# Mean folded into the covariance, shift folded into the similarity banks, ACT square roots and a new written order in a two-layer attention and expert kernel

## The edit

1. *Start.* PE runs 3 products on zeros (`dc`) before the first load lands; ACT calls a tanh at once; POOL's clearing of `Y` moves behind the first `cw_psum` and is written as 2048 four-byte elements; the first projections wait for each batch's copy instead of all four. DVE clears a larger key tile `kq` (8 tiles, in the memory of `probs`) and `xnb`, 4 memsets become 6. One more load (`bv1`, 128 x 1).
2. *Block 1.* Only the key half of `ctx_kv`'s bias is added, by a 128-row product with a row of `dc`; the value half moves to the copy of `attT` (L569). Four `ctx_kv` instead of six stand ahead of the correlation. DVE and ACT read the correlation from PSUM, the copy `corr` is gone. `cross` is written out: products that need no `qf[1]` come first; the second pass runs in two halves of the batches, each with its own signal. `ctx_keys` no longer waits for transposes; the `beta` product on PE is gone. In ACT's queue `ctx_values(3)` and `ctx_out(1)` stand ahead of the copy of `wf`.
3. *Statistics.* The norm signals per tile; 5 tiles are scaled by DVE, 3 by ACT. Roots are ACT `Sqrt` calls, with a reciprocal and one Newton step on DVE. `xn` gets a 129th column of ones, so the covariance product brings the mean, and the `w_q` product brings `w_q . mean`, as 129th columns; the 8 + 16 products of one column are gone; 6 banks of 3 blocks replace 4 of 4. The keys are scaled in two halves.
4. *Similarity.* POOL multiplies keys and `beta` (`kb`, 128x512, after `wc_ready`); PE starts each similarity bank with `ones . kb` and adds `x . M`; DVE's two copies are plain. Four such starts and three `down_all` stand ahead of `M`; three gelus ahead of its copy. The softmaxes follow gelu 7.
5. *ORDER.* All four lists are written anew with the same words. Table loads by `table` fall from 25 to 22 in it (counted from the ACT list). On DVE, `weight3.0` and `best3.1` move ahead of `norms30.0`.

The diff, cut to its core:

```diff
-        G_BANK = [6 + n % 2 if n < EH else 4 + n % 4 for n in range(2 * EH)]
+        G_BANK = [4 + n % 4 for n in range(2 * EH)]
...
+            g.wait_ge(sem("wc_ready"), 1)
+            g.tensor_tensor(kb..., ld["keysT"][:, :, :], ld["beta"]..., ALU.mult).then_inc(sem("kb_ready"), 1)
+            g.wait_ge(sem("cw_psum"), 1)
+            g.memset(Y...bitcast(F32), 0.0).then_inc(sem("Y_clear"), 1)
...
+            act.activation(scr[:, :], tg[:, 0:1], ACT.Sqrt, scale=0.0).then_inc(sem("scr_used"), 1)
+            def root(w, k, signal, ready):
+                act.wait_ge(sem(signal), 1)
+                act.activation(w[:, 1, 0:k], w[:, 0, 0:k], ACT.Sqrt).then_inc(sem(ready), 1)
...
-            for n in range(EH):
-                gelu(n)
-                if n in (1, 3, 5, 7):
-                    similar(2 + n // 2)
-            similar(6)
-            similar(7)
-            for n in range(EH, EH + 3):
+            for n in range(EARLY - 1):
                 gelu(n)
+            act.wait_ge(sem("M_psum"), 1)
+            copy(M[:, :], ps[:, 7, :], "M_ready")
+            similar(2)
+            similar(3)
+            gelu(EARLY - 1)
+            for n in range(EARLY, EH):
+                similar(n)
+                gelu(n)
             soft(0, 0)
             soft(0, 1)
-            for n in range(EH + 3, 2 * EH):
+            for n in range(EH, 2 * EH):
                 gelu(n)
...
+            def rsqrt_act(w, src, k, signal, ready):
+                v.tensor_scalar(x, src, EPS, None, ALU.add).then_inc(sem(signal), 1)
+                v.wait_ge(sem(ready), 1)
+                link(v.reciprocal(y, y))
+                link(v.scalar_tensor_tensor(u, y, -0.5, y, ALU.mult, ALU.mult))
+                link(v.tensor_tensor(u, u, x, ALU.mult))
+                link(v.scalar_tensor_tensor(y, u, 1.5, y, ALU.add, ALU.mult))
...
-            v.wait_ge(sem("mq_psum"), 1)
-            link(v.tensor_copy(var[:, 2, :], ps[:, 5, 0:16]))
-            for k in range(4):
-                v.wait_ge(sem("cw_psum"), k + 1)
+            for k, bank in enumerate(CW_BANK):
+                v.wait_ge(sem("cw_psum"), k + 1)
+                v.tensor_copy(var[:, 2, c0:c0 + m], cw[:, :, D])
+                link(v.tensor_tensor(w, cw[:, :, 0:D], ld["w_qT"][:, c0:c0 + m, :], ALU.mult))
+                i = v.tensor_reduce(var[:, 3, c0:c0 + m], w, AX, ALU.add)
...
+            for n in range(WARM):
+                i = mm(ps[:, 7, 0:384], dc[:, 0, :], dc[:, 0:3, :].rearrange("p a c -> p (a c)"))
...
-                bias(o, BKV1, 256).then_inc(sem("v_psum"), 1)
+                mm(o[:, 0:P], ones[:, 0:P], dc[:, 3, :], False, True).then_inc(sem("v_psum"), 1)
...
+            for n, t in enumerate((0, 1, 5, 2, 6, 3, 7, 4)):
+                i = mm(ps[:, 4, 0:D + 1], xn[:, t, 0:D], xn[:, t, :], n == 0, n == NT - 1)
...
+            for t in range(4):
+                shifted(t)
+            for n in range(3):
+                down_all(n)
             for c in range(16):
+                if c % 8 == 0:
+                    pe.wait_ge(sem("keyS_ready"), c // 8 + 1)
+                i = mm(ps[:, 7, c * NK:c * NK + NK], w_qT[:, c, :], keyS[:, c, :])
...
+            down_all(3)
             for t in range(4, NT):
+                shifted(t)
                 similar(t)
+                down_all(t)
```

More of the change, by code:

```diff
@@ L287, in program @@
             ["ctx", "dft"], ["x", "wkv0T", "wq0T", "rows", "ident", "ones"],
-            ["idft", "wo0T", "gates", "gamma", "beta", "pos", "bo", "tri", "io9", "io16", "Wkv1"],
+            ["idft", "wo0T", "gates", "gamma", "beta", "pos", "bo", "tri", "io9", "io16", "Wkv1", "bv1"],
             ["w_q", "w_qT", "keysT", "downT"],
@@ L441, in _ @@
             act.wait_ge(sem("consts"), 1)
-            for k in range(3):
-                ctx_values(k)
-            act.wait_ge(sem("corr_psum"), 1)
-            copy(corr[0:64, :], ps[0:64, 4, 0:L], "corr_ready", 1.0 / DK)
+            ctx_values(0)
+            ctx_values(1)
+            act.wait_ge(sem("corr_max"), 1)
+            act.activation(ew[0:64, :], ps[0:64, 4, 0:L], ACT.Exp, bias=sm[0:64, 8:9],
+                           scale=1.0 / DK).then_inc(sem("ew_ready"), 1)
+            ctx_values(2)
             ctx_out(0)
-            act.wait_ge(sem("corr_max"), 1)
-            act.activation(ew[0:64, :], corr[0:64, :], ACT.Exp, bias=sm[0:64, 8:9]).then_inc(sem("ew_ready"), 1)
+            act.wait_ge(sem("wcT_psum"), 1)
+            copy(wcT[:, :, :].rearrange("p a c -> p (a c)"), ps[:, 5, 0:128], "wcT_ready")
             ctx_values(3)
             ctx_out(1)
-            act.wait_ge(sem("wcT_psum"), 1)
-            copy(wcT[:, :, :].rearrange("p a c -> p (a c)"), ps[:, 5, 0:128], "wcT_ready")
             act.wait_ge(sem("wf_psum"), 1)
@@ L475, in _ @@
                            bias=mneg).then_inc(sem("xcT_ready"), 1)
-            act.wait_ge(sem("M_psum"), 1)
-            copy(M[:, :], ps[:, 5, :], "M_ready")
-            held = ["exp", 0]
+            root(var, 16, "cw_var", "cw_root")
+            held = ["sqrt", 0]
             def table(name, func):
@@ L568, in attend @@
                 act.wait_ge(sem("attT_psum"), b + 1)
-                copy(attT[:, :], ps[:, 2, 0:256], "attT_ready")
+                act.activation(attT[:, :], ps[:, 2, 0:256], ACT.Identity,
+                               bias=ld["bv1"][:, 0:1]).then_inc(sem("attT_ready"), 1)
             def turn_3(b, _):
@@ L1182, in _ @@
             i.then_inc(sem("cov_psum"), 1)
             for t in range(NT):
[L1184 to L1187 removed]
+                i = pe.transpose(ps[:, 2 + t // 4, (t % 4) * P:(t % 4) * P + P], xn[:, t, 0:D], ident[:, :])
             i.then_inc(sem("xn1T_psum"), 1)
+            loaded(pe, 3)
@@ L1195, in _ @@
                     i.then_inc(sem("cw_psum"), 1)
[L1196 to L1199 removed]
             def down_all(n):
[L1203 to L1208 removed]
+                if n < 3:
+                    pe.wait_ge(sem("cw_used"), 3 + n)
+                elif n >= 4:
@@ L1228, in _ @@
                 similar(t)
-            for n in range(EH):
-                down_all(n)
+            down_all(3)
             for t in range(4, NT):
+                shifted(t)
                 similar(t)
+                down_all(t)
             for n in range(EH, 2 * EH):
```

382 lines of the change are left out of this document (198 added, 184 removed).

## The program it belongs to

```python
# block 1: auto-correlation attention, 16 heads of width 8 (k, v from ctx_1024)
corr = irfft(rfft(q) * conj(rfft(k))).mean(-1)        # per batch and head, 256 lags
weights, delays = top_k(corr, 5);  w = softmax(weights)
out = sum over the 5 delays of w * roll(v, delay);    x = x + tanh(g) * (out @ Wo.T + bo)
# block 2: product keys, 1024 experts
xn = layernorm(x);  q = xn @ w_q                       # 2048 columns
q = (q - mean(q)) * rsqrt(var(q) + 1e-5) * gamma + beta    # mean, var over all 1024 tokens
sim = q . keys                                         # 2 x 8 heads x 32 keys, top 8 each, paired, top 8 of 64
h = softmax(scores) * gelu_tanh(xn . down_embed[idx]); x = x + tanh(g) * (h . up_embed[idx])
# block 3: rotary attention of x on ctx_1024, 16 heads;  block 4: router and 8 gated experts
```

## Baseline

| what | us |
|---|---|
| median of 3 timed runs | 505.21 (504.6 to 512.22) |
| the profiled execution, its own time | 505.15 |
| its span, first to last instruction | 503.3 |
| busy in the span: PE, DVE, ACT, POOL | 406.4, 330.2, 203.1, 125.9 |

### One profiled run, no edit

How to read it: one execution, slowest core, us unless ns; L and a number is a source line. 1 busy time by engine, 2 the same in 40 slices (tenths; PEclk the granted TensorE clock), 3 DMA queues, 4 the chain that set the end, 5 groups by cost and what they waited for, 6 DMA issues and landing times. The chain is left out here.

```text
span 503.3 us, 8166 instructions
## 1 busy us (share of the span) xinstructions
PE 406.4 (81%) x2882; PEld 301.6 (60%) x2882; DVE 330.2 (66%) x1259; ACT 203.1 (40%) x435; POOL 125.9 (25%) x216
## 2 busy tenths in 40 slices
PE   5999754799324444788599999999999999998996
PEld 2756654633124433556367686787777876776885
DVE  5856434195899999999989985889724545112511
ACT  1343310134421001054143873328663358876652
POOL 4000000011130243002415025333205442334453
PEclk9978877599755755559659999989899999999999
DMA  7910000000300000000000000000000000000000
GB/s 231 404 73 0 1 0 2 0 1 1 109 2 0 2 1 0 1 1 2 0 2 0 2 2 1 1 0 1 12 1 2 1 1 12 1 1 0 10 3 12
DMA packets 5469, 11.31 MB, mean 22 GB/s; under 512 B 1859, under 2 KB 4035, under 8 KB 4932
## 3 DMA queue, kind: packets, MB, share of 16 engines
q1 hardware_dynamic: 5428, 10.79, 6.1%
HBM read 10.26 MB, written 0.52 MB: 21 GB/s over the span
## 5 line engine op out<-in xcount | busy, mean ns | idle before, releaser
L371 POOL TENSOR_TENSOR Sb<-Sb 112x256 f32<-112x256 f32 x64 | 50.2, 789 | 98.3 <-ACT Sb L599 96.7
L402 ACT ACTIVATE Sb<-ps 112x256 f32<-112x256 f32 (+2 forms) x90 | 40.3, 450 | 62.7 <-PE ps L1068 51.8
L1068 PE MATMUL ps<-Y,Xb 128*128 128x32 f16 x512 | 40.0, 250 | 21.6 <-DVE Xb L897 17.9
L1068 PEld LDWEIGHTS ps<-Y,Xb 128*128 128x128 f16 x512 | 36.7, 164 | 30.4 <-DVE Xb L897 22.1
L1068 PE MATMUL ps<-dnb,Sb 112*128 112x128 f32 x384 | 50.4, 282 | 2.8 <-ACT Sb L402 1.2
L1068 PEld LDWEIGHTS ps<-dnb,Sb 112*128 112x128 f32 x384 | 47.6, 195 | 8.0 <-issue 5.1
L1068 PE MATMUL ps<-ctxTb,sb_guT 128*112 128x256 f32 x192 | 51.1, 404 | 0.4 <-ACT Sb L599 0.4
L1040 DVE SCALAR_TENSOR_TENSOR xnb<-ps,score,xnb 128x128 f32<-128x128 f32 x56 | 17.0, 344 | 49.5 <-PE ps L1068 49.4
L1068 PE MATMUL ps<-Xb,sb_guT 128*112 128x256 f32 x192 | 47.3, 387 | 0.7 <-ACT Sb L599 0.7
L344 POOL TENSOR_SCALAR tixf<-tix 128x64 f32<-128x64 uint32 x8 | 7.1, 883 | 162.7 <-DVE tix L810 162.7
L980 DVE TENSOR_REDUCE mx<-ps 128x8 f32<-128x2048 f32 x16 | 36.6, 2287 | 11.3 <-PE ps L1068 11.1
(11 more groups left out here) (240 smaller groups left out, 717.6 us busy)
## 6 DMA issues: line engine op xcount, KB each, us to landing
sb_guT<-in_guT SPq DMA_DIRECT2D x1, 2688.0 KB
dnb<-in_dn SPq DMA_DIRECT2D x1, 1344.0 KB
simb<-in_w_q SPq DMA_DIRECT2D x1, 1024.0 KB, 5.3
simb<-in_w_qT SPq DMA_DIRECT2D x1, 1024.0 KB, 7.4
Gb<-in_ctx SPq DMA_DIRECT2D x1, 512.0 KB, 3.8
Gb<-in_dft SPq DMA_DIRECT2D x1, 512.0 KB, 4.6
sb_x<-in_x SPq DMA_DIRECT2D x1, 512.0 KB
sb_downT<-in_downT SPq DMA_DIRECT2D x1, 512.0 KB, 8.4
```

The source lines that it names most:

```text
L371: g.tensor_tensor(av[:, m % 6, :], av[:, m % 6, :], up[m % 3], ALU.mult).then_inc(sem("av_ready"), 1)
L402: act.activation(dst, src, ACT.Copy, scale=scale).then_inc(sem(s), 1)
L1068: return pe.matmul(o, l, r, start=start, stop=stop)
```

## Forecast, written ahead of the run

A chain across PE, ACT and DVE was taken to bound the head, then DVE, then PE from 258.9 us. Nine head terms (-32.7) and the new order (+1.5) took 505.15 to 474.0 us, range 462 to 487.

## On the chip

Change in run time: -4.4%.

The changed kernel takes 482.81 us (median of 4 runs, 480.11 to 485.59) against 504.99 us before in the same comparison: a ratio of 0.956, 95% interval 0.951 to 0.961. That is faster by 22 us, inside the forecast range, and 8.8 us above the forecast of 474.0. The profiled execution took 483.82 us, its span is 482.0. Now and then an execution runs some per cent longer as a whole, at a lower granted clock; ratios and intervals leave such runs out, so a ratio need not be the quotient of the two medians beside it.

What follows compares the result with a forecast made beforehand.

Steps and rivals of the forecast that it cites:

- the forecast's own last test: Sign against the whole forecast: head shorter by 30 us but the end not, so the stretch behind the codes has grown.
- term 10: New order of the queues, behind the codes: work ahead of `norms30.0` costs, fewer waits save; +1.5 us, bounds -5 to +6.
- Terms 1 to 3: Start to correlation weights: faster start -2.0 us, spectral products -0.7, correlation with fewer projections queued ahead -5.0.
- Term 4: Weights to the norm: shorter inverse transform, against a queued copy of `wf`; -2.5 us, bounds -4 to +1.5.
- Term 5: Norm and covariance: fewer small DVE operations, PE waits for one scaled tile; -3.0 us, bounds -1 to -4.8.
- Term 6: Covariance to variance sums: mean products leave the path, DVE starts on the first bank; -8.0 us, bounds -6.5 to -8.5.
- Terms 7 and 8: Variance to scaled keys -0.5 us; keys to first search -4.5, as filled waits keep `M` and similarity products at full clock.
- Term 9: First search to codes: the 6.55 us wait of `weight(0,0)` for the softmax goes whole; -6.5 us.
- the order costs all: New order's early work ahead of `norms30.0` costs its full 5.9 us instead of 1.5; 478.4 us, chance 0.13.
- the two at 480.5: PE at 1.2 GHz after gaps up to the norm, chance 0.17; ACT not delivering the softmax, chance 0.06.
- The half clock in the head: PE falls back to 1.2 GHz in each gap up to the norm; 480.5 us, chance 0.17.
- The slower case: New order opens gaps in PE's full stretch and its clock falls, mean grant about 0.87; 511 us, chance 0.03.

## Looking back

### Why the prediction was right, and where it was not

The result lies in the range and on the forecast side. It does so because the range is wide enough, and not because the order was read rightly: by the forecast's own last test (the head short by 30 us and the end not) the forecast as a whole was wrong, the stretch behind the codes has grown. Set side by side, the profiled 505.15 - 33.4 + 12.1 gives 483.85, the profiled run's own 483.82; the forecast had 505.15 - 32.7 + 1.5. The error is term 10's 10.6 us, less the 0.7 that the head gave beyond its forecast.

- **Terms 1 to 3 (7.7, measured 8.5).** The transform came out at 7.13 us for 7.2, and the run without the products on zeros puts 2.1 us on them. PE reached the correlation before `cps` was ready (2.61 us idle ahead of it), so the queue of 4.1 us went whole. The correlation took 1.62 us for the 1.97 of the earlier trace rows; 0.5 had been forecast off it.
- **Term 4 (2.5, measured 3.9).** Right sign, and the loss inside it was seen too: the copy of `wf` stands at 38.54 us, and 2.3 us come back when it is moved ahead.
- **Term 5 (3.0, measured 2.8).** The square root's table load ended 0.3 us late: DVE waited 0.49 us for the root. The load takes 1.28 us (50.15 to 51.43) and the next call starts at 51.45; nothing more is seen. The Trainium skill (ScalarE: Activation LUTs, "What ACT_TABLE_LOAD costs") has a drain of about 1380 ns behind it; this trace does not show one.
- **Term 6 (8.0, measured 7.8).** DVE starts 1.95 us behind the covariance's end, as the forecast's own test asked.
- **Terms 7 and 8 (5.0, measured 3.6).** `M` went from 7.0 to 3.97 us by the fill, as the run without it confirms. The missing part is the other half of term 8: the similarity products were to run at full clock and did not (6.45 us for eight records, 0.81 each; the earlier trace rows has 0.449). The clock fell under `M` itself in this trace.
- **Term 9 (6.5, measured 6.8).** No wait is left ahead of `weight(0,0)`'s L892.
- **Term 10 (+1.5, measured +12.1; old and new lists in the same kernel 11.7).** Two steps failed. First: "DVE's stretch is full, so what counts is what stands ahead of `norms30.0`". I counted DVE's own work and took it for the path. The run with that work put back shows the same 132 us with waits in its place; what set `norms30.0`, as the traces read, was mainly the order of two products on PE against the order of their two users on DVE, and ahead of that `weight2.1` in front of `weigh1.7`. I compared each engine's list with its old self and not the lists of two engines with each other. Second: I let PE's full stretch only gain ("about 3 are DVE waits that this early work removes"). Its idle time grew by 2.4 us, two waits of 4.4 and 1.9 us among it, and its clock fell (0.74 for 1.00 in the second 20 us). What in the late lists brings this about stays open. The bound of +6 held only one of the two stretches.

Of the rivals, "the order costs all" (478.4 for 482.8) had the right place, and neither the cause nor the size; the two at 480.5 are nearer by their number alone, since nothing that they name happened in full. The half clock in the head came for the similarity products and for the covariance (grant 0.57), where the forecast had kept the old price. The slower case had the mechanism that did cost something, a lower grant in PE's stretch, at a tenth of its size (0.96 for 0.97).

### What to carry to other kernels

When the order of several in-order queues is written anew, compare the queues with each other: for every pair of results that one engine makes and another uses, see that both have the pair in the same order, and only then count the work that stands ahead. That this would have saved the loss here is read from the traces; no corrected list was run. Time two such changes apart: here a rewrite of the head worth some 30 us carried with it an order that cost 12, and only a swap of the lists alone showed it. Work that is moved forward into a wait of its own engine costs little (here at most 1.6 of 5.9 us), so its duration is no price until the wait is known.

### What the runs showed of the hardware that was not expected

TensorE's clock fell while the engine was busy. In the changed kernel `M`'s 32 records of 32 columns keep PE busy for 3.9 of 3.9 us at a grant of 0.93, and the 512-column records behind them run at 0.56, a mean between the levels of 1.2 and 2.4 GHz; with two 512-column products set among them the grant is 1.00 in both stretches, at the same wait of 0.69 us. In four of the nine traces with `M` unbroken, `M` ran at 1.00 throughout and the grant fell only in the wait behind it, so where it falls shifts; that it falls does not. The Trainium skill (TensorE: Matmul & The Clock Gate, "HAM oscillation — how this bites in real kernels") tells of a clock lost to waits for DMA; no wait of that kind is in this stretch, and here the clock was lost with the narrow records unbroken and kept with wide ones among them. Behind the gates the grant of 0.74 falls in a run that is mostly of products with 32 columns, 32 rows or 8 columns (L1107 `Y,Xb`, `Sb,KTb`, `probs,V`, `sb_rw`): between 251.9 and 273.0 us none of the gate products on `sb_guT` is among them. The old lists have three groups of these in their second 20 us, at a grant of 0.98. That this is the cause there, as it is in the head, was not tried.

GpSimd held one DVE operation and not another. `ctx_keys`'s product of two tiles in SBUF takes 0.79 us beside POOL's product of `kb`, and 0.23 without it, while the product before it, with one operand in PSUM (L713), takes 0.27 beside the same POOL product; timeline of 33 to 36 us:

```profile
33.90 1.05 POOL L339 TENSOR_TENSOR Sb<-Gb,sb_beta 128x512 f32<-128x512 f32 x1 [23.76 <-DVE Gb L767]
...
33.93 0.27 DVE L713 TENSOR_TENSOR Sb<-ps,cs 128x128 f32<-128x128 f32 x1
...
34.24 0.79 DVE L717 TENSOR_TENSOR probs<-Sb 128x64 f32<-128x64 f32 x1
...
35.79 0.23 DVE L717 TENSOR_TENSOR probs<-Sb 128x64 f32<-128x64 f32 x1
```

The clearing of `Y`, 1.81 us from 58.45 us on, lies beside DVE's variance products and reductions, and they take 0.55 us there and 0.55 us behind it. The held product is a single case. Both agree with the Trainium skill (SBUF — State Buffer, "Who interferes with whom"): two SBUF inputs are held by a GpSimd operation that reads SBUF, one SBUF input or a reduction is not held.
